# A fused transformer on 8 cores: each token half's expert block is placed inside the other half's attention

## The chip, the cores and the metric

The kernel runs on the 8 cores of one Trainium2 chip. The time is device microseconds (us) of the slowest core. There is no communication between cores: each works on one of the two batch rows and holds all 1024 tokens of it through layers 0 to 2; the outputs are split so that a core returns 32 tokens of each tile of 128. Engines in the profile: PE (TensorE matmul), PEld (TensorE weight load), DVE (VectorE), ACT (ScalarE), POOL (GpSimd), SP (SyncE, which issues the DMAs; SPq in the profile).

## The reference, cut to what matters

Two sublayers, each as `x = x + layernorm(f(layernorm(x)))`. The first f is one attention and MLP block (the "opening"). The second is a network of four layers on 1024 tokens of width 128, each:

```python
for l in range(L):                      # L = 4
    h = _rms(x, ln1_w[l])
    h = _attention(h, wq[l], wk[l], wv[l], wo[l], cos, sin, causal_bias)
                                        # 16 query heads, 4 key heads, head size 64, rope, causal softmax
    x = jnp.clip(res + h, -100.0, 100.0)
    res = x
    h = _rms(x, ln2_w[l])
    h = _moe(h, wr[l], wg[l], wu[l], wd[l])   # 8 experts, top 2 of softmax(h @ wr)
                                        # sum of comb[e] * ((silu(h @ wg[e]) * (h @ wu[e])) @ wd[e])
    x = jnp.clip(res + h, -100.0, 100.0)
```

## The kernel before, in words

**Tiling.** Tokens are cut into tiles of 128 and two halves of 512 (`HALVES`, `CH`). In the network an "attention head" n means one key group (4 query heads) for the queries of one half: `ROW[0]` gives its half and `GROUP[0]` its group, so layers 0 to 2 have eight heads in the order of halves 0, 0, 0, 1, 0, 1, 1, 1. A head of the first half has 1 + 2 + 3 + 4 = 10 key-tile steps, one of the second half 5 + 6 + 7 + 8 = 26; a layer has 144. Layer 3 needs only the 32 owned queries of each tile (256 in all); there `ROW[1]` has four heads, one a group, with two query tiles and 4 + 8 = 12 steps each, so 48.

**A head's chain.** Projections P (three banks: two of query pairs, one of the key, each three matmuls of 512 columns, because weights and activations are split into a high and a low fp32r part), the rope products on DVE (`rope`, L2584, L2585), the DMA R that swaps halves (L1438), the adds A on POOL (L1568), the high parts H on ACT, the low parts L on POOL and K on DVE (L2732), the DMAs Q that build the stacks (L1445, L1449). H waits until the head two before it has been scored, as the stacks are double. Then the row maxima M: a PE product and a DVE reduction per piece of 512 columns (L2603, L2600); a join X of two partial maxima; J turns the maxima, ACT negates them and a DMA adds them to the stack (L1455).

**A step.** Scores S are two matmuls of 512 columns (L2232, L2233) into one of two score banks, exp on ACT (L1788), values V are 16 narrow matmuls (L2254), and POOL adds the exps of a tile (L1551) for the denominators D. Seven probability buffers (`PLACES`) lie between ACT and their readers. The array is turned between wide and narrow matmuls.

**Experts.** After a layer's attention there is one block per half of 16 units (8 experts, two halves of the hidden width). A unit is gate Ug and up Uu (three matmuls of 512 columns each, L2149 to L2151), a silu in place on ACT (L1862), Hw = silu x spread routing weight (`spread`, L2756), Hf = that x up (L2762), and the down product Y (L2315) which sums over the block. Units use PSUM banks 0 to 3, the sum bank 6 or 4. Norms (clip, square, root, scale, turn T, high Nh, low Nl) and the routing (G to Gd, then one broadcast DMA B per expert) stand ahead of each block. Expert weights are loaded through two staging buffers `est`, split into `eh` on ACT and `el` on POOL. The next layer's attention weights are loaded at once (Aw, `wst`) and split on ACT and DVE (L2394).

**The order.** Every engine's instruction order is fixed at build time. `network_order` (line 653) lists all operations with costs and dependences, and `scheduled` (line 315) plays them through, each engine taking the ready one with the longest remaining chain, adjusted by `NETWORK_LEAD`, `NETWORK_SLACK` and a price for turning the array, `NETWORK_TURNING`. The PSUM banks of P, W (value projections), M and J are fixed by `ring_items` before that: banks 6 and 7 for the first items of a layer, then 2 and 3 alone until the second half's values, then 4, 5, 2, 3 in turn. An operation waits for the reader of the item that had its bank before. In layer 3 the two halves' keys belong to the same head, so that its first head needs both halves' norms.

Of the kernel before, what the change touches and what calls it, by code (L numbers as in the profile page):

```python
# [21 lines left out]
NT = SEQ // P  # L22
# [28 lines left out]
HEADS = len(ROW[0])  # L51
LAST = [max(n for n in range(HEADS) if ROW[0][n] == b) for b in range(HALVES)]
FIRST = [ROW[0].index(b) for b in range(HALVES)]
EARLY_HEADS = 2
QT = [TPC, OT]


def key_tiles(k, n, t):
    return TPC * (t + 1) if k else TPC * ROW[0][n] + t + 1


def on_diagonal(k, n, t, kt):
    return kt >= TPC * t if k else kt + 1 == key_tiles(k, n, t)
# [3 lines left out]
STEPS = [[(n, t, kt) for n in range(len(ROW[k])) for t in range(QT[k]) for kt in range(key_tiles(k, n, t))] for k in range(2)]  # L67
# [22 lines left out]
def maxima(k, n):  # L90
    return [("M", n, t, m) for t in range(QT[k]) for m in range(len(pieces(k, n, t)))]


def projections(n):
    return [("P", n, w) for w in range(3)]


def value_projections(b):
    return [("W", j) for j in (2 * b, 2 * b + 1)]


def ring_items(k):
    early, main = [], []
    if k == 0:
        early = projections(0) + value_projections(0) + projections(1) + maxima(0, 0) + [("J", 0)] + maxima(0, 1) + [("J", 1)]
        main = projections(2)
        for n in range(2, HEADS):

            ahead = (value_projections(1) if n + 1 == FIRST[1] else []) + (projections(n + 1) if n + 1 < HEADS else [])
            main += maxima(0, n) + [("J", n)] + ahead if n < FIRST[1] else ahead + maxima(0, n) + [("J", n)]  # L110
        pair = main.index(("W", 2))
    else:
        early = projections(0) + value_projections(0) + value_projections(1) + maxima(1, 0) + [("J", 0)]
        main = projections(1)
        pair = len(main)
        for n in range(1, len(ROW[1])):
            main += (projections(n + 1) if n + 1 < len(ROW[1]) else []) + maxima(1, n) + [("J", n)]
    bank = {item: 6 + i % 2 for i, item in enumerate(early)}
    bank.update({item: 2 + i % 2 if i < pair else (4, 5, 2, 3)[(i - pair) % 4] for i, item in enumerate(main)})
    before, seen_in = {}, {}  # L120
    for item in early + main:
        before[item] = seen_in.get(bank[item])
        seen_in[bank[item]] = item
    return early, main, bank, before


EARLY, MAIN, BANK, BEFORE = zip(*(ring_items(k) for k in range(2)))
EARLY_LAST = [EARLY_HEADS - 1, 0]

# [11 lines left out]
def masked_in_bank(k, n, t, m):  # L141
    return has_mask(k, n, t, m) and not masked_by_reader(k, n, t, m)


SEEDED = [{item: i for i, item in enumerate(it for it in EARLY[k] + MAIN[k] if it[0] == "M" and masked_in_bank(k, *it[1:]) and BEFORE[k][it] and BEFORE[k][it][0] != "J")}
          for k in range(2)]

MS = [{item: i for i, item in enumerate(it for n in range(len(ROW[k])) for it in maxima(k, n))} for k in range(2)]
# [3 lines left out]

PLACES = 7
UNITS = HALVES * E * 2
GATES = 4
SPLITS = 3
DOWNS = 6
NORMS = 4 * L


def kind_of(l):
    return int(l == L - 1)


# [10 lines left out]
def width(l):  # L175

    return OWNED if l == L - 1 else CH
# [137 lines left out]
def scheduled(plan, lead, slack, narrow, table, port, turning=0):  # L315
# [46 lines left out]
    def begin(i):  # L362
        return max(ready[i], free[engine[i]] + turn(i))
# [2488 lines left out]
```

## Time and profile before

| | us |
|---|---|
| median of 3 runs (1515.62 to 1519.21) | 1518.4 |
| the profiled execution, span of its slowest core, 7 | 1516.6 |
| span of the other cores | 1506.4 to 1515.6 |
| PE busy | 1372.8 |
| DVE busy | 1060.3 |
| ACT busy | 846.1 |
| POOL busy | 796.4 |

The profiled execution has its span as its own time; no second figure was recorded for it. In the profile the opening fills the time up to the first exp of layer 0 at about 330 us. Layer 1 runs from its first exp at 689.9 to that of layer 2 at 1032.9, layer 3's first exp is at 1397.0, and its last ends at 1466.5. A PE busy share does not say how densely matmuls follow each other, since their ends are modelled.

### The profile page before, as it was taken

Reading aid. Unit: us, or ns where it says so; the run is one execution under the profiler, and the core shown is the slowest. Engines: PE = TensorE matmul, PEld = TensorE weight load, DVE = VectorE, ACT = ScalarE, POOL = GpSimd, SP = SyncE. Lnnn points to the kernel's source line nnn. Section 1 sums busy time; section 2 is a strip of 40 time slices with the busy share of each in tenths; the row PEclk is TensorE's granted clock in tenths of the full one; section 3 lists DMA queues with packets and bytes.
Section 4 is the critical chain, followed back from the end, with each engine's and each line's share of the span. In section 5 each row is a group of like instructions: output and inputs, shape, how many; then the busy total and the mean of one; then the engine's idle time right before and its main releaser. Section 6 shows DMA issues by size and latency. Waiting matters only on the chain.

```text
span 1516.6 us, 34563 instructions; the slowest of 8 cores (1506.4 to 1516.6 us)
## 1 busy us (share of the span) xinstructions
PE 1372.8 (91%) x13404; PEld 949.4 (63%) x13404; DVE 1060.3 (70%) x1959; ACT 846.1 (56%) x1574; POOL 796.4 (53%) x640
## 2 busy tenths in 40 slices
PE   5899999878999999998999999988999999976976
PEld 3465455446666787666666787656666787644755
DVE  6777777468858765687859765687859765756745
ACT  5288667755454656646444656547444656553743
POOL 3333000154676986245666986246667986223861
PEclk9799999989999999999999999999999999986987
DMA  4456203042513202674414202664324201644202
GB/s 112 75 119 129 33 2 67 22 112 69 135 36 86 50 3 60 164 162 100 91 45 92 52 8 56 168 150 113 88 48 92 50 11 58 153 112 97 58 1 64
DMA packets 94483, 119.20 MB, mean 79 GB/s; under 512 B 22392, under 2 KB 62784, under 8 KB 94320
## 3 DMA queue, kind: packets, MB, share of 16 engines
q1 hardware_dynamic: 94064, 116.91, 33.6%
q8 instruction: 108, 1.77, 0.5%
q14 instruction: 55, 0.45, 0.1%
q10 hardware_dynamic: 256, 0.07, 0.0%
HBM read 47.70 MB, written 2.33 MB: 33 GB/s over the span
## 4 chain that ended last, share of the span: by engine, by line
PE 54%; DVE 17%; POOL 10%; DMA 6%; issue 5%; ACT 4%; SPq 4%; POOLq 0%; DVEq 0%; ACTq 0%
PE psA L2254 8%; POOL xw L1551 7%; PE psA L2232 6%; DVE mxp L2603 5%; PE psA L2233 5%; PE psA L2021 4%; PE psA L2315 4%; PE psA L2002 4%; PE psA L2201 4%; PE psA L2149 3%; PE psA L2032 3%; PE psA L2151 3%; DMA rbp<-rab 3%; PE psA L2150 3%; POOL rab L1568 2%
## 5 line engine op out<-in xcount | busy, mean ns | idle before, releaser
L1788 ACT ACTIVATE prob<-psA 128x512 f32<-128x512 f32 x480 | 268.2, 595 | 230.2 <-PE psA L2233 174.5
L1551 POOL TENSOR_TENSOR xw<-xw,prob 128x512 f32<-128x512 f32 x284 | 368.5, 1298 | 45.4 <-ACT prob L1788 9.3
L2254 PE MATMUL psA<-prob,vv 128*32 128x128 f32 x7680 | 253.6, 276 | 6.6 <-DVE inner L2722 2.7
L2254 PEld LDWEIGHTS psA<-prob,vv 128*32 128x32 f32 x7680 | 205.0, 110 | 44.2 <-issue 36.6
L2232 PE MATMUL psA<-qs,ks 128*128 128x512 f32 x480 | 212.3, 442 | 19.4 <-DMA qs<-mrow 12.9
L2201 PE MATMUL psA<-ks,qs 128*128 128x512 f32 (+3 forms) x624 | 194.3, 393 | 15.4 <-DVE mxq L2600 5.9
L1551 POOL TENSOR_TENSOR xw<-prob 128x512 f32<-128x512 f32 x92 | 120.2, 1309 | 146.7 <-ACT prob L1788 100.2
L2233 PE MATMUL psA<-qs,ks 128*128 128x512 f32 x480 | 191.8, 400 | 0.0
L2494 DVE TENSOR_REDUCE mxp<-psA 128x1 f32<-128x1024 f32 x128 | 151.9, 1219 | 48.6 <-PE psA L2002 46.0
L1582 POOL TENSOR_TENSOR el<-est,eh 128x512 fp32r<-128x512 f32 x56 | 72.6, 1303 | 184.6 <-ACT eh L1857 184.6
L2603 DVE TENSOR_REDUCE mxp<-psA 128x1 f32<-128x512 f32 (+2 forms) x244 | 151.1, 681 | 22.8 <-PE psA L2201 22.3
L1696 ACT ACTIVATE pr<-psA 128x512 f32<-128x512 f32 x256 | 133.8, 603 | 50.9 <-PE psA L2032 33.6
L1568 POOL TENSOR_TENSOR rab<-rab,rbp 128x512 f32<-128x512 f32 x84 | 105.9, 1281 | 102.1 <-DMA rbp<-rab 102.1
L2201 PEld LDWEIGHTS psA<-ks,qs 128*128 128x128 f32 x624 | 107.5, 193 | 77.8 <-DVE mxq L2600 20.5
L2600 DVE CUSTOM_DVE_ANT_0 psA<-psA,maskq 128x512 f32<-128x512 f32 (+1 forms) x224 | 137.9, 652 | 18.9 <-PE psA L2201 17.3
L2547 DVE RECIPROCAL rden<-psA 128x128 f32<-128x128 f32 x104 | 99.0, 951 | 70.8 <-PE psA L2269 59.6
L2232 PEld LDWEIGHTS psA<-qs,ks 128*128 128x128 f32 x480 | 91.4, 191 | 71.5 <-issue 26.2
L2149 PE MATMUL psA<-xh,eh 128*128 128x512 f32 (+1 forms) x224 | 106.6, 476 | 7.2 <-DVE gate L2756 7.1
L2756 DVE TENSOR_TENSOR gate<-psA,spread 128x512 f32<-128x512 f32 (+1 forms) x112 | 72.7, 649 | 52.9 <-PE psA L2315 24.9
L1862 ACT ACTIVATE psA<-psA 128x512 f32<-128x512 f32 (+1 forms) x112 | 61.3, 550 | 84.0 <-PE psA L2151 83.4
L2315 PE MATMUL psA<-gate,ed 128*128 128x512 f32 (+1 forms) x224 | 103.4, 563 | 0.0
L2233 PEld LDWEIGHTS psA<-qs,ks 128*128 128x128 f32 x480 | 92.3, 192 | 8.8
(222 smaller groups left out, 2381.4 us busy)
## 6 DMA issues: line engine op xcount, KB each, us to landing
qs<-qt SPq DMA_DIRECT2D x96, 256.0 KB, 4.5
rbp<-rab SPq DMA_DIRECT2D x112, 192.0 KB, 3.6
spread<-routing_weights SPq DMA_DIRECT2D x48, 256.0 KB, 4.1
est<-in_L_ffn_wg SPq DMA_DIRECT2D x56, 128.0 KB, 2.5
est<-in_L_ffn_wu SPq DMA_DIRECT2D x56, 128.0 KB, 3.0
ed<-in_L_ffn_wd SPq DMA_DIRECT2D x56, 128.0 KB, 3.0
qs<-qs SPq DMA_DIRECT2D x24, 256.0 KB, 4.9
qst<-thi SPq DMA_DIRECT2D x24, 128.0 KB, 2.5
```

Source lines behind the costliest of these rows:

```text
L1551: g.tensor_tensor(total, before, prob[:, x % PLACES, :], ALU.add).then_inc(s_su, 1)
L1568: g.tensor_tensor(ra[:, w, :], ra[:, w, :], rbp[:, w, :], ALU.add).then_inc(s_ad, 1)
L1788: act(prob[:, x % PLACES, :], psS[:, x % 2, :], ACT.Exp, scale=float(HD) ** -0.5).then_inc(s_ex, 1)
L2149: mm(dst, high[:, w0:w1], xhs, start=start, stop=False, skip_group_check=True)
L2201: ins = mm(bank[:, i, :], stack(qs1[j], l)[:, h + i, t * P:(t + 1) * P], ks[g][:, 0, k0:k1], start=(i == 0 and seed is None), stop=not mas ...
L2232: mm(psS[:, x % 2, :], ks[g][:, 0, tile], stack(qs1[j], l)[:, :, qs], start=not masked, stop=False, skip_group_check=True)
L2233: mm(psS[:, x % 2, :], ks[g][:, 1, tile], stack(qs2[j], l)[:, :, qs], start=False, stop=True, skip_group_check=True).then_inc(s_qk, 1)
L2254: ins = mm(psO[T % 2][h * QD:(h + 1) * QD, e * P:(e + 1) * P], vv[:, kt, v0:v0 + QD], prob[:, x % PLACES, h * P:(h + 1) * P], start=(kt == ...
L2315: mm(banks[expert_bank(b)][:, 0:m], ed[w % DOWNS][:, f, :], gate[:, n % GATES, 0:m], start=first, stop=final, skip_group_check=True).then_ ...
L2494: vec.tensor_reduce(mxp1[:, o % 2, h * TPC + t:h * TPC + t + 1], pair("M", o, t, h), AX.X, ALU.max).then_inc(s_mx1, 1)
L2600: vec.tensor_tensor_reduce(out=bank[:, 0, :], in0=bank[:, 0, :], in1=maskq[k][:, CH - (k1 - k0):CH], scale=1.0, scalar=LOWEST, op0=ALU.add ...
L2603: vec.tensor_reduce(dst, bank, AX.X, ALU.max).then_inc(s_mr, 1)
```

## The change

Heads run by half: four of the first, then four of the second, in all layers. The expert block of half b of layer l is a break in the sequence of attention steps: all 16 units run between two steps, whose scores wait for the block's last silus, at the places in `BLOCK_AT`. Everything but S (values, projections, maxima, norms) may still run inside a block. Half 0 of layers 0 and 1: before head 5. Half 1 of layers 0 and 1: in the next layer's head 1, before its third query tile. Layer 2: half 0 before the last query tile of head 7, half 1 before layer 3's first step.

```diff
-ROW = [[0, 0, 0, 1, 0, 1, 1, 1], [0] * NKV]
-GROUP = [[0, 1, 2, 0, 3, 1, 2, 3], list(range(NKV))]
+HEADS = HALVES * NKV
+ROW = [n // NKV for n in range(HEADS)]
+GROUP = [n % NKV for n in range(HEADS)]
-QT = [TPC, OT]
+QT = [TPC, 1]
+BLOCK_AT = {(0, 0): STEP_AT[0, NKV + 1, 0, 0], (0, 1): STEP_AT[1, 1, 2, 0], (1, 0): STEP_AT[1, NKV + 1, 0, 0], (1, 1): STEP_AT[2, 1, 2, 0],
+            (2, 0): STEP_AT[2, HEADS - 1, TPC - 1, 0], (2, 1): STEP_AT[3, 0, 0, 0], (3, 0): len(ALL_STEPS)}
+
+def step_before_unit(n):
+
+    l, b, e, _ = unit(n)
+    x = BLOCK_AT[l, b]
+    if e or b and BLOCK_AT[l, 0] == x:
+        return None
+    return max(y for y in (x - 1, x - 2) if y % 2 == n % 2)
+
+def unit_before_step(x):
+
+    lasts = [l * UNITS + (b + 1) * (UNITS // HALVES) - 1 for (l, b), y in BLOCK_AT.items() if y <= x < y + 2]
+    return max(lasts) - (max(lasts) - x) % 2 if lasts else None
```

Norms are listed in the order in which they now come, (l, after attention, half 0), (l + 1, before attention, half 0), then the same of half 1. Layer 3 has eight heads, each one query tile of 128 owned queries against 4 or 8 key tiles: 48 steps as before, 8 query projections of 2 x 3 matmuls of 128 columns and 8 key projections. Its owned rows are gathered half by half.

PSUM: the planner hands out banks as it goes. Banks 2 to 5 are one pool for P, W, M, J, the norms' turns, routing, the up products Uu, a block's sum Y and its turn Yt (`EARLY_BANK` keeps 6 and 7 for layer 0's first items); `readers` and `emptied` name what frees them.

```diff
-def scheduled(plan, lead, slack, narrow, table, port, turning=0):
+def scheduled(plan, lead, slack, narrow, table, port, turning, ring, held):
+    def vacant(i):
+
+        at = [(max([0] + [seen[a] + reach(engine[a], engine[i]) for a in readers]), bank) for bank, (_, whole, readers) in held.items()
+              if (whole or engine[i] != "scalar") and all(a in seen for a in readers)]
+        return min(at) if at else (float("inf"), None)
+
     def begin(i):
-        return max(ready[i], free[engine[i]] + turn(i))
+        return max(ready[i], free[engine[i]] + turn(i), vacant(i)[0] if i in takes else 0)
...
+        if i in takes:
+            bank, (item, whole, readers) = vacant(i)[1], takes[i]
+            taken[item], held[bank] = (bank, held[bank][0]), takes[i]
-NETWORK_TURNING = 3520
+NETWORK_TURNING = 9447
```

`NETWORK_LEAD` now has a value for nearly every kind of operation, and `NETWORK_SLACK` other values (tensor 140 to 104, scalar 440 to 192, vector 190 to 175, gpsimd 1860 to 0, sync 3870 to 20097).

A unit's gate product goes to a score bank; the silu writes it to SBUF, and the two products change places:

```diff
-                    bank = banks[2 * n % 4][:, 0:width(n // UNITS)]
+                    bank = psS[:, n % 2, 0:width(n // UNITS)]
+                    if n >= GATES:
+                        a.wait_ge(s_yd, gate_before(n) + 1)
                     a.wait_ge(s_gg, n + 1)
-                    act(bank, bank, ACT.Silu).then_inc(s_si, 1)
+                    act(gate_of(n), bank, ACT.Silu).then_inc(s_si, 1)
...
-                    vec.tensor_tensor(gate[:, n % GATES, 0:m], banks[2 * n % 4][:, 0:m], spread[:, n // 2 % SPREADS, 0:m], ALU.mult).then_inc(s_hw, 1)
+                    v.wait_ge(s_gu, n + 1)
+                    vec.tensor_tensor(gate_of(n), gate_of(n), bank_of("Uu", n)[:, 0:width(n // UNITS)], ALU.mult).then_inc(s_hw, 1)
...
-                    vec.tensor_tensor(gate[:, n % GATES, 0:m], gate[:, n % GATES, 0:m], banks[(2 * n + 1) % 4][:, 0:m], ALU.mult).then_inc(s_hf, 1)
+                    v.wait_ge(s_wb[n // 2 % SPREADS], 16 * loads(n // 2, SPREADS))
+                    vec.tensor_tensor(gate_of(n), gate_of(n), spread[:, n // 2 % SPREADS, 0:width(n // UNITS)], ALU.mult).then_inc(s_hf, 1)
```

The attention weights of the next layer come one group at a time (Cw, four DMAs) through the `est` buffers, between the expert loads in the order `LOADS`, are copied on ACT (Ch) and subtracted on POOL (Cl); the output weights (Ow) are loaded when the last tile of the group's second-half head has been projected:

```diff
+    LOADS += following + experts[0] + experts[1] if l == L - 2 else experts[0] + following + sum(experts[1:], [])
...
+                    a.wait_ge(*staged(("C", i[0])))
+                    a.wait_ge(s_pj, projected(l - 1, FIRST[1] + g, parts(0) - 1) + 1)
+                    a.wait_ge(s_vp, 4 * l)
+                    act(wah[:, g, :], stage_of(("C", i[0]))[:, 0:WA], ACT.Copy).then_inc(s_ch, 1)
...
+                    g.tensor_tensor(wal[:, i[0] % NKV, :], stage_of(("C", i[0]))[:, 0:WA], wah[:, i[0] % NKV, :], ALU.subtract).then_inc(s_cl, 1)
```

The wait of H for the head two before it now also holds from one layer to the next.

## Rows read from the trace of the kernel before

**Rows 1.** The page: its head and its busy shares.
```profile
span 1516.6 us, 34563 instructions; the slowest of 8 cores (1506.4 to 1516.6 us)
PE 1372.8 (91%) x13404; PEld 949.4 (63%) x13404; DVE 1060.3 (70%) x1959; ACT 846.1 (56%) x1574; POOL 796.4 (53%) x640
```

**Rows 2.** Stretches: length; PE, PEld, DVE, ACT, POOL busy (x); PEclk, DMA share, GB/s.
```profile
330.00:424.50 94.50, 82.37 (x840) 58.91 (x839) 75.86 (x154) 47.48 (x95) 46.30 (x36) 0.91 0.38 90
424.50:589.70 165.20, 160.82 (x2434) 123.55 (x2433) 106.81 (x222) 91.72 (x171) 138.91 (x109) 1.00 0.20 45
629.50:689.90 60.40, 51.47 (x193) 34.10 (x192) 46.78 (x82) 32.10 (x56) 22.93 (x18) 0.96 0.77 178
689.90:769.30 79.40, 71.77 (x800) 50.82 (x800) 64.85 (x136) 39.54 (x75) 42.31 (x33) 0.95 0.35 78
769.30:933.60 164.30, 160.67 (x2433) 123.45 (x2432) 106.84 (x222) 91.81 (x171) 138.92 (x109) 1.00 0.20 46
933.60:968.20 34.60, 34.59 (x144) 23.30 (x144) 27.29 (x52) 22.17 (x37) 9.64 (x8) 1.00 0.42 121
968.20:1032.90 64.70, 56.07 (x206) 36.26 (x205) 47.79 (x85) 33.31 (x58) 24.27 (x19) 0.97 0.70 171
1032.90:1111.30 78.40, 70.53 (x800) 49.98 (x799) 64.60 (x137) 39.44 (x75) 42.34 (x33) 0.96 0.37 85
1350.30:1397.00 46.70, 25.25 (x88) 16.42 (x87) 26.57 (x51) 15.71 (x29) 11.60 (x9) 0.72 0.33 76
1397.00:1466.50 69.50, 67.46 (x978) 49.47 (x980) 44.61 (x96) 49.07 (x91) 59.04 (x46) 0.97 0.20 44
```

**Rows 3.** Timeline of DVE, SP and ACT where layer 1 passes to head 3.
```profile
748.31 9.05 DVE L2603 TENSOR_REDUCE mxp<-psA 128x1 f32<-128x512 f32 x15
...
766.67 0.56 SPq L1455 DMA_DIRECT2D qs<-mrow  x1
...
769.27 1.08 ACT L1788 ACTIVATE prob<-psA 128x512 f32<-128x512 f32 x2 [1.33 <-PE psA L2233]
```

**Rows 4.** Timeline of PE in layer 0's head 6.
```profile
549.68 0.39 PE L2233 MATMUL psA<-qs,ks 128*128 128x512 f32 x1
549.91 0.40 PE L2201 MATMUL psA<-ks,qs 128*128 128x512 f32 x1
...
551.37 1.52 PE L2254 MATMUL psA<-prob,vv 128*32 128x128 f32 x48
```

**Rows 5.** GpSimd: layer 1's head 7 by stretch, then its timeline in layer 0.
```profile
902.40:933.60 31.20, 31.20 (x538) 25.00 (x537) 10.95 (x26) 18.88 (x34) 27.45 (x22) 1.00 0.10 28
...
582.04 8.41 POOL L1551 TENSOR_TENSOR xw<-xw,prob 128x512 f32<-128x512 f32 x6
```

**Rows 6.** Timelines of layer 3: the chain of its last head, in order.
```profile
1418.74 3.26 SPq L1438 DMA_DIRECT2D rbp<-rab  x4
...
1427.78 0.40 PE L2233 MATMUL psA<-qs,ks 128*128 128x512 f32 x1
...
1430.19 2.60 SPq L1445 DMA_DIRECT2D qs<-qt  x4
...
1439.47 0.70 DVE L2600 CUSTOM_DVE_ANT_0 psA<-psA,maskq 128x512 f32<-128x512 f32 x1 [2.96 <-PE psA L2201]
...
1448.81 0.16 DVE L2614 TENSOR_TENSOR mxq<-mxp 128x4 f32<-128x4 f32 x1
...
1453.26 1.08 ACT L1788 ACTIVATE prob<-psA 128x512 f32<-128x512 f32 x2 [1.22 <-PE psA L2233]
```

**Rows 7.** Sources L2732 and L2762: duration ns min/median/max, first and last start.
```profile
L2732 DVE TENSOR_TENSOR ks<-rab,ks x32: 689/890/1647, 307.6 to 1435.2; 64x512 fp32r<-64x512 f32 x32
...
L2762 DVE TENSOR_TENSOR gate<-gate,psA x112: 420/686/690, 593.0 to 1507.0; 128x512 f32<-128x512 f32 x96, 128x256 f32<-128x256 f32 x16
```

**Rows 8.** Chain of waits from layer 2's experts to layer 3: start us, us.
```profile
1350.41 2.59 PE psA L2315 x6
...
1395.78 0.80 PE psA L2232
```

More of the change, by code:

```diff
@@ L87, in has_split, with kind_of, maxima, parts @@
     return any(split_maximum(k, n, t) for t in range(QT[k]))
[L90 to L128, printed above, removed]
+def kind_of(l):
+    return int(l == L - 1)
+def maxima(l, n):
+    k = kind_of(l)
+    return [("M", l, n, t, m) for t in range(QT[k]) for m in range(len(pieces(k, n, t)))]
+def parts(k):
+    return 2 if k else 3
+def projections(l, n):
+    return [("P", l, n, w) for w in range(parts(kind_of(l)))]
+def value_projections(l, b):
+    return [("W", l, j) for j in (2 * b, 2 * b + 1)]
 def has_mask(k, n, t, m):
@@ L353, in scheduled @@
     mode, loaded, pool = None, None, (-1, -1)
+    takes = {place[key]: (item, whole, [place[a] for a in readers]) for key, (item, whole, readers) in ring.items()}
+    held, taken = {bank: (item, False, [place[a] for a in readers]) for bank, (item, readers) in held.items()}, {}
     for i, n in enumerate(missing):
@@ new lines, in project @@
+        before, final = older(l, n), parts(k) - 1
+        weighed = [("gpsimd", ("Cl", l * NKV + GROUP[n]))] if l else []
+        stage("tensor", item, 6 * 116 if k and w == 0 else 3 * CH * STREAM, ("vector", ("Nl", NORM_AT[l, 0, ROW[n]])), *weighed, *turn)
+        wide = 0.5 if k and w == 0 else 1
+        stage("vector", item, 136 + 1069 * wide, ("tensor", item), slot_free(*before, w) if before else None)
+        stage("gpsimd", ("A", l, n, w), 60 + 1165 * wide, ("land", ("R", l, n)))
+        held = older(l, n, 2)
@@ L785, in attended_step @@
+        start = [("tensor", ("Row", "C", LATE))] if x == 0 else []
+        expert = unit_before_step(x)
+        if expert is not None:
+            start = [("scalar", ("Si", expert))]
+        values = [("scalar", ("W", l, 2 * ROW[n] + 1))] if n in FIRST else []
+        early = [("scalar", ("J", 0, EARLY_HEADS - 1))] if l == 0 and n == 0 and t < 2 and kt == 0 else []
         if on_diagonal(k, n, t, kt):
[L786 removed]
@@ L845, in network_order @@
+        if e == 0 and f == 0:
+            ring("tensor", ("Ug", n), ("Y", g))
     row = ("Row",)
@@ new lines, in network_order @@
+    for q, (l, w, b) in enumerate(NORM):
+        if w:
+            end = (LAST[b] if l < L - 1 else LAST[1])
+            clip(q, ("vector", ("O", l, end, QT[kind_of(l)] - 1)))
+            norm(q, ("vector", ("Nc", q)))
+            route(l, b)
+        elif l:
+            experts_done(l - 1, b)
+            norm(q, ("vector", ("Nc", q)))
+        else:
+            norm(q, ("scalar", ("Row", "Nm", 4, 1)) if b else None)
+    for b in range(HALVES):
+        stage("sync", ("Oi", b), 2500, ("vector", ("Nc", NORM_AT[L - 1, 0, b])))
+        stage("land", ("Oi", b), 3000, ("sync", ("Oi", b)))
@@ new lines, in network_order @@
+    for l in range(L):
+        for n in range(HEADS):
+            for item in projections(l, n):
+                project(item)
+            if n in FIRST:
+                for item in value_projections(l, ROW[n]):
+                    project(item)
+    items = [(l, n) for l in range(L) for n in range(HEADS)]
+    done = []
+    for l, n in items:
+        for item in maxima(l, n):
+            maximum(item, ("scalar", ("Mz", *done[-1][1:])) if done and done[-1] in SEEDED else ("tensor", done[-1]) if done else None)
+            done.append(item)
+        turn_maximum(l, n)
@@ L889, in network_order @@
+    for x in range(len(ALL_STEPS)):
+        attended_step(x)
+    for what, w in LOADS:
+        (expert_weights if what == "E" else attention_weights)(w)
+    for l in range(1, L):
+        router_weights(l)
+    for n in range(UNITS * (L - 1) + UNITS // HALVES):
+        expert_unit(n)
     experts_done(L - 1, 0)
```

861 lines of the change are left out of this document (436 added, 425 removed), and 15 rows, old and new, of the table NETWORK_LEAD.

## The prediction, made before the changed kernel had run

> **What bounds the kernel now.** I read the busy shares first. TensorE is busy for 91% of the span, VectorE 70%, ScalarE 56%, GpSimd 53% [rows 1]. The question is therefore where TensorE stands still or runs at the low clock. The table of stretches answers it [rows 2]: in layers 0 to 2, heads 0 to 2, heads 3 to 7, and the seam from the first to the second block and into the next layer. A stretch's visible loss is its length less TensorE's busy time, plus that busy time times (1 less the granted clock). For layer 1:
> - heads 0 to 2 (79.4 us): 7.6 idle + 3.6 clock = 11.2
> - heads 3 to 7 (164.3 us): 3.6
> - first expert block (34.6 us): nothing; 16 units in 34.6 us is the full pace
> - second block and start of layer 2 (64.7 us): 8.6 + 1.7 = 10.3.
>
> Heads 0 to 2 of layers 0 and 2 lose 12.1 + 7.4 = 19.5 and 7.9 + 2.8 = 10.7, the seam into layer 1 loses 8.9 + 2.1 = 11.0; heads 3 to 7 of layer 0 lose 4.4. After layer 2's experts come 46.7 us in which TensorE works 25.3 us at clock 0.72, then 69.5 us of layer 3's attention. The tail of 50.1 us is after it.
>
> Why head 2 is slow: the next head is the first of the second token half, and its row maxima are a train on VectorE whose first 15 reads take 9.05 us from 748.31 on; the negated maxima are sent at 766.67 and head 3's first exp comes at 769.3 [rows 3]. A head of 10 steps cannot cover that chain.
>
> Inside "busy" there is more. A 512-column matmul is drawn 0.40 us long, yet the next starts 0.23 us later [rows 4], so a wait up to 0.17 us leaves no idle time. By that pitch a layer's TensorE work is: scores 144 x 2 x 0.23 = 66, values 144 x 0.45 (48 matmuls in 1.52 us, less the last one's tail, over 3) = 65, maxima 144 x 0.23 = 33, projections 24 x 3 x 0.23 = 17, units 32 x (6 x 0.23 + 0.86) = 72, the rest (output projections, denominators, value projections, norms, routing; estimated at 9 matmul pitches per tile of 32, and 8) about 30: some 283 of layer 1's 343 us. 25 of the 60 us are visible losses; some 35 are short waits and turns of the array between wide and narrow matmuls.
>
> GpSimd sets the pace in the late heads: layer 1's head 7 has 22 GpSimd instructions in 31.2 us, 1.42 each, and six adds in a row take 8.41 us, 1.40 each [rows 5]. Nothing in the change makes these fewer, so the 26-step heads stay as they are, 31 to 36 us.
>
> **The change part by part.**
>
> *Blocks inside attention, heads by half.* The first half's block of layers 0 and 1 runs before head 5, after a whole 26-step head (35 us) in which its norm and routing can end. The second half's block runs in the next layer's head 1, after 13 steps (20 us or more). So no norm, projection or rope chain stands alone at a seam. Of the seams' 11.0 + 10.3 us I count 18 as regained. The short heads lose 19.5 + 11.2 + 10.7 = 41.4. One passage from a short head to a long one stays per layer (from head 3 to 4), and short heads now follow each other: a head's queries may be written only when the head two before has been scored, then come the copies, the maxima and their transfer. In layer 3 that chain runs from the last score of the head two before (1427.78) over the copies (1430.19) and the first maximum (1439.47) to the last (1448.81) and the exp (1453.26) [rows 6]: 25.5 us with 12 maxima, so 24 with a 10-step head's 10, while its predecessor lasts 15 to 22. The block inside head 1 covers one such chain, so I count 24 of the 41.4. Long heads: 0. Together 42 (bounds 18, the seams alone, and 63, all).
>
> *Banks planned per item.* Before, the items ahead of the second half's values have two banks of the ring; now all have banks 2 to 5, gate matmuls take the two score banks, and one ring bank holds a block's sums for 35 us. The gate bank is free after the silu instead of after a VectorE product. This, and the planner's dearer array turn, works on the 35 us per layer of short waits. No row separates them. Bounds: -10 per layer (a ring one bank short in the blocks) and +18 (half of the 35); I take 6, nearer the middle of these, 18 in all.
>
> *Attention weights by group.* Gone: four loads of wst with their ScalarE and VectorE splits (1.76 us each on VectorE); added: 12 groups' copies and subtracts on ScalarE and GpSimd through the two expert staging buffers. 12 x 1.3 = 16 us of GpSimd, at the pitch of an expert subtract, lie beside blocks, where GpSimd is busy 9.6 of 34.6 us [rows 2]. In SP's queue they take the place of the old loads. 0, bounds -10 (they land among the late heads' adds) and +2.
>
> *Unit arithmetic.* Before, both VectorE products of a unit read PSUM (median 0.686 us, never over 0.690 [rows 7]). Now the second reads `gate` and `spread`, both in SBUF. The nearest row is the key subtract, which also reads SBUF twice: 0.69 to 1.65 us for one shape [rows 7]. The spread is as long as one GpSimd add. The Trainium skill (SBUF — State Buffer, section "Who interferes with whom") says that a VectorE instruction with two SBUF inputs and a GpSimd instruction that reads SBUF lock each other out for a whole instruction; by that rule every such product can wait for a whole GpSimd add where before none could, and the row above agrees with it. In a block GpSimd is busy 28% of the time (9.6 of 34.6 [rows 2]) in instructions of 1.3 us; half of one, 28% of the time, is 0.2 us more per product, 20 us of VectorE in all, whose share of such a block is 79% (27.3 of 34.6). Four gate slots lie between it and TensorE. On the path: 0, bounds 0 and 112 x 0.96.
>
> *Layer 3 by half.* Two things are moved ahead of the wait: the first half's projections and maxima run in block (2,1), and heads 0 to 3 need that half alone. Before, from the last silu (1350.3) to the last exp (1466.5) are 116.2 us. After, with E the end of block (2,1): heads 0 and 1 at once, 4 steps each, over at E+8. That chain takes [rows 6] 2.4 + 9.3 + 0.78 per maximum + 4.4 us: 19 us with 4 maxima, 22 with 8. Head 2 starts at E+4+19 = E+23, head 3 at E+27 and is over at E+31. Head 4 starts at E+26+22 = E+48; its half's own norm, rope and maxima are ready earlier, by 45.4 (the chain before, 1350.41 to 1395.78 [rows 8]) less 4 maxima of 0.78 = 42. It lasts 10 us for 8 steps (the last head's 12 steps take 13.2, from 1453.26 to 1466.5), head 5 begins at E+58, head 6 at E+57+22 = E+79, and heads 6 and 7 are over at E+98. Added: 5 us before block (2,1), whose norm waits for layer 2's last head, and 6 us of work moved into the block. 98 + 5 + 6 = 109: 7 gained (bounds -15, each pair of heads 6 us later, and +30, chains hidden). SP issues twice as many rope and query copies here, 8 x (3.26 + 2.60) = 47 of 98 us [rows 6], with two single copies a head beside them; it fits. The tail is as before.
>
> **Sum.** Against the profiled span of 1516.6: 42 + 18 + 0 + 0 + 7 = 67, so 1449.6. The profiled span stands 1.8 below the median of 1518.4, and what lies around it is in that 1.8, so the forecast is **1451**.
>
> **The rivals.**
> 1. *Fuller pipeline.* All 63 us of visible loss in short heads and seams go, 14 per layer of short waits, 15 in layer 3: 120, so 1398. For it: heads 5 to 7 and the blocks show TensorE busy 98 to 100% at clock 1.00. Against: short heads in a row bring their own chain. 0.12.
> 2. *Only the seams.* The short heads keep their losses, the ring is a bank short in the blocks, and layer 3 gains nothing: 18 to 30 gained, about 1492. For it: eight short chains in layer 3 against four longer ones. 0.17.
> 3. *Slower than before.* The second product of each unit meets a GpSimd instruction. 1.65 - 0.69 = 0.96 us, 112 times, on the path 107 us: 1451 + 107 = 1558. It decides from 67/112 = 0.60 us per unit on. For it: the key subtract's median is already 0.89, and TensorE's order is fixed, so a late product holds all behind it. Against: GpSimd is idle most of a block, and four gate slots. 0.06.
> 4. *The change only moves the waits.* The blocks' norms or weights come late at the new places, -5 to +5: 1518. Little speaks for it. 0.04.
>
> **How the numbers follow.** My forecast, with its own range of 1425 to 1475, has 0.61. Range: 1405 to 1495; it holds the forecast and nearly all of rival 2, and leaves out rival 1's better half and rivals 3 and 4. Within 0.3% (1513.8 to 1523.0) is about what a measurement of this kernel can't tell from no change. Faster by more: 0.61 + 0.12 + 0.17 = 0.90; within: 0.03; slower: 0.07.
>
> **What would show it.** Right: no stretch like 968 to 1033 or 1350 to 1397 in which TensorE is under 90% busy at clock below 1; a layer (first exp to first exp, with both blocks) of 320 to 325 us; blocks of 35 to 38 us; layer 3's last exp about 98 us after block (2,1). Wrong: blocks of over 40 us, or the product of gate and spread at over 1 us (rival 3); short heads of over 25 us (rival 2); layers of 305 us (rival 1).

## The result, and the profile after

The changed kernel takes 1493.2 us (median of 4 runs, 1492.8 to 1495.6) against 1518.8 beside it: a ratio of 0.984, 95% interval 0.982 to 0.987. It is faster by 1.6%, and inside the range, but the forecast was 1451: of 67 us expected, some 25 came. The profiled run has a span of 1493.8. An execution is now and then in a slower state, with a lower granted clock on the cores of a die; the ratios here compare fast runs, and e9's trace, taken in a slow one, is read on a core of the undisturbed die.

The page after, its head and busy shares (against [rows 1]):

```profile
span 1493.8 us, 34980 instructions; the slowest of 8 cores (1476.4 to 1493.8 us)
PE 1356.0 (91%) x13427; PEld 953.0 (64%) x13427; DVE 1092.6 (73%) x1961; ACT 840.5 (56%) x1583; POOL 818.5 (55%) x660
```

TensorE is 16.8 us less busy for the same work, which fits fewer short waits inside its drawn durations, but doesn't prove them; VectorE is 32 us busier. Stretches of layer 1 after, core 7 (columns as in [rows 2]): head 0, block (0,1), head 2, head 3, head 4, head 6, and the whole period from first exp to first exp; under it layer 3: block (2,0) to block (2,1), and the end of block (2,1) to the last exp:

```profile
627.70:656.00 28.30, 23.20 (x181) 16.19 (x184) 23.14 (x48) 15.56 (x34) 21.12 (x17) 0.88 0.44 101
661.50:697.40 35.90, 33.83 (x149) 22.64 (x148) 28.43 (x40) 14.99 (x27) 15.05 (x11) 1.00 0.64 148
717.40:742.40 25.00, 22.48 (x311) 17.37 (x310) 22.15 (x47) 13.70 (x26) 15.59 (x13) 1.00 0.62 139
742.40:769.20 26.80, 25.32 (x274) 17.70 (x273) 25.18 (x54) 11.65 (x21) 13.82 (x11) 1.00 0.35 78
769.20:804.20 35.00, 32.50 (x429) 26.14 (x428) 24.15 (x46) 23.08 (x45) 29.14 (x23) 0.95 0.17 47
880.80:922.80 42.00, 40.97 (x541) 30.90 (x542) 31.03 (x61) 24.53 (x48) 36.58 (x29) 1.00 0.22 55
627.70:960.20 332.50, 313.83 (x3577) 233.78 (x3577) 258.92 (x491) 183.66 (x340) 222.12 (x173) 0.98 0.38 88
...
1260.40:1292.20 31.80, 25.95 (x307) 20.33 (x306) 17.36 (x38) 15.26 (x32) 10.20 (x8) 0.79 0.16 43
1332.30:1446.90 114.60, 96.05 (x1066) 64.20 (x1065) 65.16 (x130) 62.75 (x120) 64.47 (x56) 0.90 0.22 49
```

The same two stretches of the kernel before: its layer 1, and from the end of block (2,0) to the last exp:

```profile
689.90:1032.90 343.00, 323.10 (x3579) 233.84 (x3579) 246.77 (x493) 186.82 (x340) 215.14 (x168) 0.98 0.35 84
...
1309.70:1466.50 156.80, 132.14 (x1207) 91.97 (x1209) 99.39 (x191) 86.48 (x158) 80.97 (x63) 0.90 0.36 84
```

The reader is to see three things. The block inside attention runs at nearly full pace (33.8 of 35.9 us busy), and the seam of 60.4 us in [rows 2] is gone. But head 0 is now a stretch of the kind that the prediction said would not be left: 28.3 us, 82% busy, at clock 0.88. So a layer takes 332.5 us, not 320 to 325 (327.9 to 332.5 on the eight cores, before 337.0 to 343.0): TensorE is idle 18.7 us of it, before 19.9. By the measure of the prediction (idle plus clock) heads 0, 2, 3 and 4 lose 7.9 + 2.5 + 1.5 + 4.1 = 16.0 us; before, all eight heads lost 14.8. And layer 3 lost: from the end of block (2,0) to the last exp it is 1260.4 to 1446.9, 186.5 us; 7.8 of these are 8 steps that belong to layer 2 (31.8 less the 24.0 of e9, below), so 178.7 against 156.8. Block (2,1) in it is 40.1 us long, where the prediction had named over 40 as a sign of being wrong.

By section, with the 7.8 us counted to layer 2: first exp at 337.5 instead of 329.8 (+7.7); from there to layer 3's begin 930.7 instead of 979.9 (-49.2); layer 3 +21.9; behind the last exp 46.9 instead of 50.1 (-3.2). The sum is -22.8, the difference of the two spans.

A norm in head 0 of layer 2, and what is beside it (timeline of three engines, start and length in us):

```profile
975.56 1.29 POOL L1733 TENSOR_TENSOR xw<-prob 128x512 f32<-128x512 f32 x1
975.57 1.30 DVE L2693 TENSOR_TENSOR rstd<-std 128x4 f32<-128x4 f32 x1
...
976.82 1.25 POOL L1751 TENSOR_TENSOR rab<-rab,rbp 128x512 f32<-128x512 f32 x1
976.90 1.18 DVE L2695 SCALAR_TENSOR_TENSOR rstd<-rstd,msq 128x4 f32<-128x4 f32 x1
978.03 1.25 POOL L1760 TENSOR_TENSOR qs<-rab,qt 128x512 fp32r<-128x512 f32 x1
978.12 1.19 DVE L2697 SCALAR_TENSOR_TENSOR rstd<-rstd,std 128x4 f32<-128x4 f32 x1
...
979.34 1.28 ACT L1950 ACTIVATE normed<-inner,rstd 128x128 f32<-128x128 f32 x4 [3.47 <-DVE rstd L2697]
...
980.12 0.47 PE L2293 MATMUL psA<-xh,wah 128*128 128x512 f32 x1 [3.30 <-DVE mxq L2735]
```

There are three dependent steps on four columns. Each starts as a GpSimd instruction has begun and ends as it ends: together 3.7 us for work of 0.5. VectorE is in order, so the maxima behind them are late too, and TensorE's next projection, which needs a bank from those maxima, stands 3.3 us. These steps do not name GpSimd as what they wait for; only their length tells it. By source, the product of gate and spread and the last root step after, then that step before:

```profile
L2890 DVE TENSOR_TENSOR gate<-gate,spread x112: 413/692/1828, 471.7 to 1484.0; 128x512 f32<-128x512 f32 x96, 128x256 f32<-128x256 f32 x16
...
L2697 DVE SCALAR_TENSOR_TENSOR rstd<-rstd,std x16: 160/1172/1196, 281.6 to 1490.7; 128x4 f32<-128x4 f32 x14, 128x2 f32<-128x2 f32 x2
```

```profile
L2560 DVE SCALAR_TENSOR_TENSOR rstd<-rstd,std x16: 161/163/1200, 281.3 to 1513.6; 128x4 f32<-128x4 f32 x14, 128x2 f32<-128x2 f32 x2
```

The median of that step went from 0.16 to 1.17 us. In the 13 norms of four columns behind 300 us the three steps take 530 + 630 + 869 ns on average, before 305 + 163 + 402.

### The profile page after: what moved, and what is told of

Read it like the earlier page. It is cut to its first block and busy times, and to the rows that moved or that the text cites. A ratio compares the mean times of both kernels' runs of the same rounds, so it can differ in the third digit from the quotient of the medians.

```text
span 1493.8 us, 34980 instructions; the slowest of 8 cores (1476.4 to 1493.8 us)
## 1 busy us (share of the span) xinstructions
PE 1356.0 (91%) x13427; PEld 953.0 (64%) x13427; DVE 1092.6 (73%) x1961; ACT 840.5 (56%) x1583; POOL 818.5 (55%) x660
## 5 line engine op out<-in xcount | busy, mean ns | idle before, releaser
L1981 ACT ACTIVATE prob<-psA 128x512 f32<-128x512 f32 x480 | 273.3, 594 | 230.8 <-PE psA L2381 176.4
L2351 PE MATMUL psA<-ks,qs 128*128 128x512 f32 (+3 forms) x624 | 191.0, 387 | 16.9 <-DVE mxq L2735 5.6
L2738 DVE TENSOR_REDUCE mxp<-psA 128x1 f32<-128x512 f32 (+2 forms) x244 | 154.1, 682 | 28.3 <-PE psA L2351 27.6
L1767 POOL TENSOR_TENSOR el<-est,eh 128x512 fp32r<-128x512 f32 x56 | 76.9, 1375 | 164.9 <-ACT eh L2045 160.1
L1751 POOL TENSOR_TENSOR rab<-rab,rbp 128x512 f32<-128x512 f32 (+1 forms) x88 | 109.9, 1258 | 56.8 <-DMA rbp<-rab 56.4
L2052 ACT ACTIVATE gate<-psA 128x512 f32<-128x512 f32 (+1 forms) x112 | 62.5, 565 | 84.5 <-PE psA L2458 65.4
L2885 DVE TENSOR_TENSOR gate<-gate,psA 128x512 f32<-128x512 f32 (+1 forms) x112 | 72.0, 644 | 48.9 <-ACT gate L2052 42.6
```

Of the source, the lines that this page charges most:

```text
L1981: act(prob[:, x % PLACES, :], psS[:, x % 2, :], ACT.Exp, scale=float(HD) ** -0.5).then_inc(s_ex, 1)
L2351: ins = mm(bank[:, i, :], stack(qs1[j], l)[:, h + i, t * P:(t + 1) * P], ks[g][:, 0, k0:k1], start=(i == 0 and seed is None), stop=not mas ...
L2738: vec.tensor_reduce(dst, bank, AX.X, ALU.max).then_inc(s_mr, 1)
```

## The experiments

Times are compared by their ratio to runs of the kernel before beside them; 0.001 is 1.5 us. The order of all engines comes from the planner, so an edit of a stage moves other work too; where a kernel kept the order of its parent, its expectation says so.

**e1, the interleaving undone.**

```
-BLOCK_AT = {(0, 0): STEP_AT[0, NKV + 1, 0, 0], (0, 1): STEP_AT[1, 1, 2, 0], ...}
+BLOCK_AT = {(l, b): STEP_AT[l + 1, 0, 0, 0] for l in range(L - 1) for b in range(HALVES)}
```

> The kernel after (1493.2 us), with every pair of expert blocks put at the end of its layer, ahead of the next layer's first head, instead of inside the attention; heads by token half, banks per item, attention weights by group and layer 3 by half stay. The order's due times are not chosen anew for it. Theory A (the blocks inside the attention are what pays: two seams and the cover of the short heads): the short heads of about 25 us lose their cover only where a block stood in them, and three layers get both ends of their blocks back, so 1535 to 1570 us, above the kernel before (1518). Rival B (the gain comes from banks per item and heads by half, and the interleaving only trades one place for another, since heads 5 to 7 grew by 16 us a layer): 1485 to 1505.

Measured: 1568.5, ratio 1.033 (1.029 to 1.037). Theory A, rival B is out. Heads by half with the blocks at the layer's end are slower than the kernel before; a layer takes 361.9 us, and 23.5 us lie between its two blocks (layer 1 from first exp to first exp, and that stretch):

```profile
688.00:1049.90 361.90, 331.58 (x3578) 238.82 (x3577) 258.16 (x492) 182.89 (x337) 218.23 (x169) 0.95 0.32 78
971.10:994.60 23.50, 16.05 (x132) 10.97 (x130) 15.34 (x34) 12.00 (x27) 5.35 (x4) 0.78 0.28 80
```

The 75 us between it and the kernel after are an upper bound of what the places of the blocks are worth, since the due times were not chosen for this layout.

**e2, both products with a PSUM operand.**

```
-Hw: gate = gate * up bank      Hf: gate = gate * spread
+Hw: up bank = up bank * spread Hf: gate = gate * up bank   (bank free after Hf, up matmul behind Gt)
```

> The kernel after, with up x spread written in place in the bank and gate x bank as the second product, so that neither of the 224 products reads two SBUF tiles; the up bank is freed by the second product instead of the first. Theory A (the second product with two SBUF inputs costs 0.2 us more but VectorE has the room): within 5 us of the kernel after, 1488 to 1498. Rival B (its stretches, up to 1.83 us, delay the down product inside the blocks): blocks shrink by 1 to 2 us each, 1480 to 1486. Rival C (banks held longer): 1498 to 1510.

Measured: 0.991 (0.989 to 0.994), 1505.6, 11 us slower than the kernel after. The products were as short as hoped (687 and 697 ns on average at 512 columns), yet the whole was slower. The time is that of rival C; whether the bank held longer or the order that follows from it costs the 11 us, this run doesn't tell, and it says nothing yet on what the stretches cost.

**e3, the attention weights' subtract on VectorE.**

```
-gpsimd: g.tensor_tensor(wal[...], stage, wah[...], ALU.subtract)
+vector: vec.tensor_tensor(wal[...], stage, wah[...], ALU.subtract)
```

> The kernel after, with the 12 subtractions that make the low parts of the attention weights (1.22 us each on GpSimd, in heads 5 to 7 of a layer) done on VectorE. Theory A (heads 5 to 7 of 118 to 121 us a layer are held by GpSimd, which is busy 29.8 to 36.6 us of 37 to 42): each layer's stretch shortens by most of 4 x 1.22, together 8 to 15 us, 1478 to 1486. Rival B (these heads are held by TensorE, which has 39.5 of 41.1 and 41.0 of 42.0 us busy, by work that was moved into them): no change, 1490 to 1497.

Measured: 0.991 (0.988 to 0.995), 1506.2. Neither theory: it is 11 us slower. No gain from relieving GpSimd in heads 5 to 7 shows; whether the subtract on VectorE or the order that follows from it costs the 11 us, this run doesn't tell.

**e4, a place in the query stacks for each head of layer 3.**

```
+c0 = n // 2 * GQ * P        (stack(t, l, n): columns c0 to c0 + GQ * P)
-H waits for the last scores of head n - 2
+H waits for it in layers 0 to 2 and in heads 0 and 1 of layer 3
```

> The kernel after, with a place of its own in the query stacks for each head of layer 3, so that a head's high parts no longer wait for the last scores of the head two before it. Theory A (layer 3 takes 114.6 us behind block (2,1) where 98 were forecast, because of this wait, once in each of eight heads of 12 to 20 us): layer 3 falls to 98 to 105 us, the whole to 1478 to 1486. Rival B (it is held by TensorE and its clock: of the 114.6 us TensorE is busy 96, the clock 0.73 to 0.89 in three of the windows): 1489 to 1496.

Measured: 1497.7, 0.987 (0.984 to 0.989), no difference from the kernel after that the intervals show. The time is near that of rival B, but the trace doesn't bear out its reason. Heads 4 to 7 do follow each other faster (first exps 10 to 14 us apart, in the kernel after 15 to 17). Ahead of them it was lost again: 31.8 us between the two blocks of layer 2 became 38 to 41, and the first exp behind block (2,1) came after 16 us instead of 2.5. From block (2,0) to the last exp it is 184.9 to 188.6 us on the eight cores, in the kernel after 183.9 to 186.6. e13 takes this up.

**e5, the root steps left out.**

```
-a: std = exp(-0.5 ln)   v: refine(...), three steps
+a: rstd = exp(-0.5 ln)  v: v.sem_inc(s_ni, N_ROOT)
```

> The kernel after in its own order, with the three small VectorE steps left out that refine a norm's inverse root in the network (13 norms; the root is taken as ScalarE writes it, so this part of the computation is missing). In the kernel before they took 305, 163 and 402 ns on average, together 0.87 us a norm; in the kernel after 530, 630 and 869 ns, together 2.03 us, because more of them meet a GpSimd instruction: alone each takes 0.16 us, the others up to 1.30. Theory A (the norms now run beside the attention of the other half, their small steps wait for whole GpSimd sums, and the norms are on the path of TensorE): the time falls by 10 to 25 us, to 1468 to 1483. Rival B (the stretches are covered, as the norm has the other half's heads beside it): no change, 1489 to 1497.

Measured: 0.971 (0.964 to 0.977) against 0.984: 21 us faster than the kernel after, give or take 10. Heads 0 and 4 of layer 1 and its whole period in e5:

```profile
625.20:648.40 23.20, 20.56 (x181) 13.96 (x184) 19.42 (x45) 15.55 (x34) 21.10 (x17) 1.00 0.50 116
759.90:791.50 31.60, 31.25 (x429) 24.80 (x428) 21.95 (x43) 22.87 (x45) 28.27 (x23) 1.00 0.20 52
625.20:947.30 322.10, 309.43 (x3577) 230.89 (x3577) 250.28 (x479) 183.70 (x340) 222.45 (x173) 1.00 0.37 91
```

Head 0 went from 28.3 to 23.2 us and back to clock 1.00, head 4 from 35.0 to 31.6, the layer from 332.5 to 322.1, within the 320 to 325 of the forecast. These are the slowest cores of two runs; over all eight the layer takes 327.9 to 332.5 us in the kernel after and 320.2 to 323.5 in e5, so it isn't the choice of core. Layer 3 did not gain: 185.9 us from block (2,0) to the last exp.

**e6, the product of gate and spread with one input; e7, both.**

```
-vec.tensor_tensor(gate_of(n), gate_of(n), spread[...], ALU.mult)
+vec.tensor_reduce(gate_of(n), gate_of(n) as [P, m, 1], AX.X, ALU.max)
```

> The kernel after in its own order, with the 112 products of gate and spread (two SBUF inputs, 0.87 us on average, up to 1.83) replaced by a reduction over an axis of one element of the same size and place (one input, 0.68 us at every time as in the rows of the running maxima); the routing weight is thus left out. Theory A (the stretches delay the down products in the blocks): 5 to 12 us faster than the kernel after, 1481 to 1488. Rival B (VectorE has room in the blocks, 32.8 of 35.5 us busy): within 3 us of 1493.

> e5 and e6 together (refinement of the inverse roots and the routing weight left out), in the order of the kernel after. If both are on the path and independent, the two gains add up: 1460 to 1475. If one covers the other, the time is that of the better one within 3 us. If neither is on the path, 1489 to 1497.

e6 leaves out the routing weight, e7 the weight and the root steps.

Measured: e6 0.978 (0.972 to 0.983), 10 us faster than the kernel after, with intervals that touch at the edge, so the 10 us are uncertain by themselves; the step is 684 ns on average at 512 columns where it was 925. Block (0,1) bears it out: 34.9 to 35.9 us on the eight cores of the kernel after, 33.1 to 33.2 in e6. e7 0.965 (0.960 to 0.970), 29 us faster: 21 and 10 add up.

**e8, the root steps left out of the kernel before.**

> The kernel before (1518.4 us) in its own order, with the same three small root steps of the 13 norms left out as in e5. Theory A (it is the change that put the norms beside GpSimd's sums: here three of four of these steps take 0.16 us and the norms have the second half's heads or a block around them): 3 to 9 us faster, 1510 to 1516, that is less than half of the gain of e5 (20 us). Rival B (the norms lie on the path in both kernels alike): 13 to 20 us faster, 1498 to 1506.

Measured: 0.998 (0.996 to 0.9995): 3.5 us. Theory A. So of e5's 21 us some 17 were brought by the change (the intervals allow 7 to 28): the same steps were there before, but GpSimd met fewer of them, 0.87 us a norm against 2.03.

**e9, block (2,0) at the layer's end.**

```
-(2, 0): STEP_AT[2, HEADS - 1, TPC - 1, 0]
+(2, 0): STEP_AT[3, 0, 0, 0]
```

> The kernel after with block (2,0) behind the last head of layer 2 instead of ahead of its last query tile, so that both blocks of layer 2 follow each other as in the kernel before. In the kernel after, 31.8 us lie between block (2,0) and block (2,1), with 8 steps of layer 2 and 26.0 us of TensorE in them at a clock of 0.79; in the kernel before it was 1.7 us. Theory A (these 31.8 us are work, the first heads of layer 3 and their norm, that is only put ahead of block (2,1)): the stretch falls by the 8 steps alone, to 20 to 24 us, and the time stays within 4 us of 1493. Rival B (block (2,0) covers the norm and the router of the second half when it stands behind all heads): the stretch falls to 5 to 10 us and the time by 8 to 14, to 1479 to 1485.

Measured: 0.986 (0.983 to 0.989), not told apart from the kernel after. Between the blocks, on core 0 (24.0 us on every core):

```profile
1266.50:1290.50 24.00, 17.27 (x135) 12.78 (x134) 15.69 (x35) 10.23 (x23) 1.26 (x1) 0.77 0.21 55
```

Theory A on the numbers, but "is work" is only half of it: of 24.0 us 6.7 are idle and 17.3 run at clock 0.77. Timelines of the kernel after show what stands there: the last output projection of layer 2, then two norms together, then layer 3's first projections at the low clock, and only then the block's first gate:

```profile
1277.17 0.71 PE L2428 MATMUL psA<-wos,att 128*128 128x128 f32 x4 [1.02 <-DVE att L2687]
1282.18 2.28 PE L2122 MATMUL psA<-ident,normed 128*128 128x128 f32 x8 [4.29 <-ACT normed L1950]
```

In e9, too, the layer's last output projections come after the block, so that the block covers nothing of the norm.

**e10, the order planned from measured durations.**

```
-FIXED: ("vector", "Ni"): 480;  Hf 68 + 536;  K 604;  El 1225;  ("vector", "Row", "Ni"): 560
+FIXED: ("vector", "Ni"): 1950; Hf 300 + 536; K 850;  El 1305;  ("vector", "Row", "Ni"): 2000   (due times anew)
```

> The kernel after with nothing changed but the durations from which its order is planned, and the due times chosen anew for them: 1.95 us for the root steps of a norm (measured 2.03, planned with 0.48), 0.84 for the product of gate and spread (0.60 planned, 0.87 measured), 0.85 for the low part of a key (0.60, 0.95), 1.31 for the low parts made on GpSimd (1.23, 1.37), 2.0 for the opening's root steps (0.56, measured about 3). Theory A (the forecast gain went because the order was laid out for steps that are shorter than they are beside GpSimd's sums): work is put behind the norms, and the first exp, 7.7 us late, comes back: 12 to 24 us faster than the kernel after, 1470 to 1481. Rival B (the stretches are on the path in any order): within 5 us of 1493.

Measured: 0.984 (0.981 to 0.986): nothing gained, rival B. The first exp came at 329.8 us, as early as in the kernel before, and the whole was no faster. Whether that early start was worth something that the new order lost elsewhere, this run doesn't tell. Knowing of the stretches doesn't avoid them: the three root steps still take 1.50 us a norm (391 + 473 + 634 ns).

**e11, root steps with a PSUM operand, and layer 3's stacks apart (e10's other durations, due times anew).**

```
+a: bank of T = exp(-0.5 ln), std = exp(-0.5 ln)       (the bank is taken at this stage)
+v: bank = bank * std;  bank = bank * -0.5 * msq;  rstd = (bank + 1.5) * std
```

> e10's durations, and two changes that keep the result: the root steps of 12 norms have one operand in the norm's PSUM bank (ScalarE writes the root a second time, there, and the bank is taken 2 to 3 us earlier), so that none of them reads two SBUF tiles, and each head of layer 3 has its own place in the query stacks, as in e4. The order is chosen anew. Theory A (two SBUF operands are what makes a small step wait for a whole GpSimd instruction): the root steps fall to 0.16 to 0.2 us each at every time, and the whole gains what e5 gained and part of layer 3's loss beside what e10 gains: 1448 to 1465. Rival B (any small step beside a sum waits): they keep 0.5 to 0.9 us on average, 1468 to 1480.

Measured: 1459.5, 0.963 (0.960 to 0.965), 33 us faster than the kernel after and 57 faster than the kernel before, with nothing of the computation left out. Its last root step in the 13 norms that have it in a bank, and the stretch from block (2,1) to the last exp:

```profile
L2696 DVE SCALAR_TENSOR_TENSOR rstd<-psA,std x13: 159/161/163, 442.6 to 1416.3; 128x4 f32<-128x4 f32 x12, 128x2 f32<-128x2 f32 x1
...
1309.20:1408.80 99.60, 90.73 (x1065) 60.38 (x1063) 63.93 (x140) 62.18 (x118) 65.22 (x55) 0.97 0.24 53
```

Not once longer than 0.163 us, beside the same sums; the two steps before it take at most 0.211. Together the three take 0.51 us a norm. e12 and e13 below account for 10.5 and 12.5 of the 33 us; the other 10 came with the new order and are not separated. One small step stayed stretched, though it reads a single SBUF tile:

```profile
L2829 DVE TENSOR_SCALAR msq<-vsum 128x4 f32<-128x4 f32 x13 | 7.0, 535 | 0.4
```

It takes 0.17 us where nothing meets it, and 0.535 on average here. So an SBUF pair isn't the only way for a small VectorE step to be stretched. What this one costs wasn't tried.

**e12, the same kernel and order with those few columns in SBUF.**

```
-return bank_of("T", q)[:, c0:c0 + n]
+return {"y": std2, "r": rstd}[what][:, t0:t0 + n]
```

> e11 (1459.5 us) in its own order, with the root steps' second copy and their intermediate value in SBUF instead of the norm's bank; ScalarE still writes the root twice and the bank is still taken early, so only the place of these few columns differs. Theory A (a VectorE step of two SBUF operands waits for a GpSimd instruction, one with an operand in PSUM doesn't, and the norms are on the path): the steps go back from 0.16 us each to 0.4 to 0.9 on average and the time rises by 8 to 20 us, to 1468 to 1479. Rival B (the gain of e11 comes from the order and from layer 3's stacks): within 4 us of e11.

Measured: 0.969 (0.968 to 0.971), 10.5 us slower than e11. Theory A: only the operands' place differs, and the three steps together take 1.56 us a norm (364 + 474 + 717 ns), the last of them again up to 1.25:

```profile
L2695 DVE SCALAR_TENSOR_TENSOR rstd<-rstd,std x16: 161/164/1250, 281.6 to 1472.8; 128x4 f32<-128x4 f32 x14, 128x2 f32<-128x2 f32 x2
```

**e13, e11 with layer 3's stacks shared again.**

> e11 with the places of layer 3's query stacks shared again, so that a head's high parts wait for the last scores of the head two before it; due times as in e11. In e11 99.6 us lie between the start of block (2,1) and the last exp less the block's own 37.4 (98 was forecast), in the kernel after 114.6. Theory A (that wait holds the eight short heads of layer 3 once the order can use the freedom, which in e4 it wasn't chosen for): 8 to 15 us slower than e11, 1467 to 1475, with 110 to 115 us again. Rival B (layer 3 gained from the order and from the root steps of its norms): within 4 us of e11.

Measured: 0.971 (0.969 to 0.973), 12.5 us slower than e11, with 115.8 us from block (2,1) to the last exp on the slowest core:

```profile
1311.20:1427.00 115.80, 97.93 (x1068) 67.66 (x1066) 63.64 (x133) 63.88 (x121) 65.79 (x57) 0.87 0.22 49
```

Theory A. Taking the freedom away costs 12 to 16 us under due times that were chosen with it (on the eight cores the stretch is 98.6 to 100.6 us in e11, 112.3 to 117.2 in e13); giving it in e4 under due times chosen without it brought nothing. So 12 to 16 is an upper bound, as in e1: shared stacks with e11's root steps and due times of their own weren't run.

## Why the prediction missed, step by step

**Blocks inside attention, heads by half (42 us).** Direction and mechanism hold (e1). Seams: they went, as forecast. Short heads: 24 of 41.4 us were to come back, and in layer 1 heads 0, 2, 3 and 4 lose as much as the heads did before. What failed is not the chain of queries and maxima that was priced, but a chain that was not: a norm on which the next block waits now runs inside heads 0 and 4 (before: beside blocks and at seams), where GpSimd has sums to do, and each of its three small steps can wait for one. That is the first term missing from the sum, about 17 us (e5 less e8). With all else equal, the place of a few operands alone was worth 10.5 us (e11, e12). Without the stretched steps the layer is at the forecast's length.

**"The 26-step heads stay as they are, 31 to 36 us."** Wrong as a statement: heads 5 to 7 of layer 1 grew from 102.1 to 120.5 us, since the next layer's projections and maxima moved into them. It cost nothing by itself: TensorE is busy 41.0 of 42.0 us in head 6. A forecast by period was safe from this, one by head was not.

**Banks per item (18 us).** Not separated by any run. TensorE's busy time in layer 1 fell by 9.3 us for the same instructions, which is room for the 6 us a layer, no proof. The 35 us of short waits behind this term hang on "the rest", about 30. Its working doesn't come out (9 pitches of 0.23 us in each of 32 tiles are 66), though the size is about right: a tile's output projection and denominators take 0.53 and 0.21 us in layer 0's head 6 of the kernel before (from 550.84 and from 552.71), 24 us in 32 tiles.

**Attention weights by group (0).** e3 found no gain in relieving GpSimd of them; nothing contradicts 0, and no run tests the term by itself.

**Unit arithmetic (0).** The size was foreseen (0.2 us a product, measured 925 less 686 = 0.24 at 512 columns), the effect was not: the four gate slots do not cover it, and some 10 us are on the path (e6), 0.09 us for each of the 112. Rival 3's mechanism was real, at a tenth of its price. The Trainium skill (SBUF — State Buffer, "Who interferes with whom") says that VectorE contends for its second input only where both come from SBUF, and that the loser waits out the whole instruction. The trace agrees, e11 and e12 above all: 0.16 us for the last step at every time with one operand in PSUM, up to 1.25 with none. The prediction applied that rule to the one new instruction of the change. It had to be applied to every old one that the change moves beside GpSimd's work; [rows 7] already had the key subtract as such a step.

**Layer 3 by half (7 us).** The largest miss: a loss of 21.9 instead, 29 short. With E the end of block (2,1), three parts, +16.6, +17.3 and -4.8:
- Behind the block, 114.6 us instead of 98. The length priced for the chain behind the head two before (19 us with 4 maxima, 22 with 8) was right for heads 2, 5, 6 and 7: from that head's last scores to their first exp they took 19, 22, 23 and 24 us. Two things in the sum failed. Heads 0 and 1 were to be over at E+8; head 1's last scores end at E+14.8. And the chains of heads 3 and 4 took 31 and 29 us. Head 2 came at E+25.8 (E+23 forecast), head 3 at E+46.1 instead of E+27, heads 4 to 7 at 58.1, 72.8, 88.8 and 105.9 instead of 48, 58, 79 and about 88. Rows on the way to head 3: head 1's last score, then head 3's copies to the stack, the product and the reduction of its first maximum, and its first exp:

```profile
1346.66 0.40 PE L2381 MATMUL psA<-qs,ks 128*128 128x512 f32 x1
...
1351.57 2.60 SPq L1627 DMA_DIRECT2D qs<-qt  x4
...
1367.52 0.70 PE L2351 MATMUL psA<-ks,qs 128*128 128x512 f32 x1 [0.18 <-DVE rab L2716]
...
1368.39 0.70 DVE L2735 CUSTOM_DVE_ANT_0 psA<-psA,maskq 128x512 f32<-128x512 f32 x1 [0.30 <-PE psA L2351]
...
1378.39 0.60 ACT L1981 ACTIVATE prob<-psA 128x512 f32<-128x512 f32 x1 [3.60 <-PE psA L2381]
```

  From the copies to the first maximum it is 16.8 us; the prediction had 9.3. The product stands in TensorE's order behind values and output projections of earlier heads. Whether another order would have it sooner stays open.
  With the stacks apart (e11) the stretch is 99.6, near the forecast's 98, but that is luck, by another course: its first exp comes only at E+20.7, head 3 still at E+41.7, and it is heads 4 to 7, at 55.8, 68.5, 79.1 and 90.8, that follow each other closely. Between the blocks e11 has 36.8 us, 5 more than the kernel after.
- "5 us before block (2,1)", on top of 1.7: it is 31.8, and 24.0 without the 8 steps (e9). In the kernel before, block (2,0) (1274.9 to 1309.7) covered the chain from the last head's output through its norm, which was under way at 1281.9. In the kernel after the norm stands alone, and what TensorE has besides runs at clock 0.77 to 0.79.
- The 6 us "moved into the block" went ahead of it instead: the block takes 40.1 us, where 38.9 + 6 was counted.

Whether another order closes the 24 us stays open: in e9 the block moved, and the output projections moved with it. Whether layer 3 by half is worth having at all wasn't tried on its own.

**Tail, first exp (unchanged).** The tail was 3.2 us shorter, the first exp 7.7 us late. In e10 the early start came back and no gain with it, so what the late start costs stays open.

**Sum.** Short by 44 against the span: about 17 for the root steps, about 10 for the product, 29 for layer 3, and against them 12 to spare in the rest (where in it, no run tells). That the time lies inside the range is partly luck: terms of this size were left out. Rival 2's time, 1492, is the one measured, and two of its three conditions were met. The short heads of layer 1 lost as much as before (head 0 is 28.3 us and head 3 26.8, over its sign of 25), and layer 3 gained nothing. What it didn't name is why: norm steps stretched beside GpSimd. Its third condition, a ring one bank short in the blocks, was not tried by itself; blocks (0,0) to (1,1) took 35 to 37 us on core 7.

## What to carry to other kernels

When a change makes two streams overlap, list every instruction that will now run beside the other stream's engine, not only the new ones: the smallest, a dependent chain on four columns, had the largest price of these, because each link can pay nearly a whole instruction of the neighbour. One operand in PSUM freed these two-operand steps of that. And an experiment that removes one wait, in an order planned around it, gives only one side: give the order the new freedom before the wait is called harmless, and compare each version under its own due times before a price is put on it.

## What the hardware showed that was not expected

The last root step of a norm, 0.16 us of two-operand work on VectorE, took 0.16 us or 1.17 to 1.20 and nothing between, in all 16 places of the kernel after, on all eight cores: it pays nothing or nearly a whole GpSimd instruction. The first of the three steps also took values between (0.45 and 0.97 us). GpSimd's share of busy time is not the chance of such a meeting. It was 28% in the estimate for a block, and the chain at 975.6 us paid three times running, since each link came up just as GpSimd had begun its next instruction. The price of a step can't be read from its wait either: the profile shows it as a longer busy time with no releaser, so a minimum and a median far apart are the sign to look for.
